# Rotary attention's softmax in halves: subtract, scale and one wide exponential in place of eight narrow ones

## What was changed

VectorE subtracts the maxima from the scores of a half as it reads them from PSUM, and writes the differences to `p_sc` in SBUF; GpSimd multiplies them in place by `q_rms`; ScalarE takes one exponential of 512 columns in place. The bias tiles are gone. The next block's scores now wait for the subtraction in place of the exponentials. The subtraction also waits for the transposes of the block before last, which shares its half of `p_sc`. The order of calls on each engine stays as it was.

```diff
-            def exp_bias(n, h):
+            def exp_scale(n, h):
 
                 c, j = divmod(n, CHUNK_BLOCKS)
                 pool.wait_ge(q_rms_ready, c + 1)
                 pool.wait_ge(max_ready, 2 * n + h + 1)
-                tt(p_neg[:, n % 2, some_heads(h)], p_max[:, n % 2, some_heads(h)],
-                   q_neg[c][:, j * HEADS:(j + 1) * HEADS][:, some_heads(h)], ALU.mult).then_inc(neg_ready, 1)
+                below = p_sc[:, n % 2, half_cols(h)].rearrange("p (q s) -> p q s", s=SEQ)
+                scale = q_rms[c][:, j * HEADS:(j + 1) * HEADS][:, some_heads(h)]
+                tt(below, below, scale.unsqueeze(2).to_broadcast([P, HEADS // 2, SEQ]), ALU.mult).then_inc(neg_ready, 1)
...
                 if n > 0:
-                    pe.wait_ge(e_ready, 2 * (n - 1) + h + 1)
+                    pe.wait_ge(max_ready, 2 * (n - 1) + h + 1)
...
             def softmax_exp(n, h):
 
-                c, j = divmod(n, CHUNK_BLOCKS)
                 act.wait_ge(neg_ready, 2 * n + h + 1)
-                for q in range(HEADS // 2):
-                    at = h * HEADS // 2 + q
-                    ins = go(p_sc[:, n % 2, at * SEQ:(at + 1) * SEQ], score_ps[h][:, q * SEQ:(q + 1) * SEQ],
-                             ACT.Exp, bias=p_neg[:, n % 2, at:at + 1],
-                             scale=q_rms[c][:, j * HEADS + at:j * HEADS + at + 1])
-                ins.then_inc(e_ready, 1)
+                go(p_sc[:, n % 2, half_cols(h)], p_sc[:, n % 2, half_cols(h)], ACT.Exp).then_inc(e_ready, 1)
...
-                ts(q_neg[c][:], q_rms[c][:], -1.0, None, ALU.mult).then_inc(q_rms_ready, 1)
+                dve.sem_inc(q_rms_ready, 1)
 
             def scores_max(n, h):
                 dve.wait_ge(scores_done, 2 * n + h + 1)
-                vec.tensor_reduce(p_max[:, n % 2, some_heads(h)], score_ps[h][:].rearrange("p (q s) -> p q s", s=SEQ),
-                                  AX_X, ALU.max).then_inc(max_ready, 1)
+                wait_if(dve, pT_done, 2 * (n - 1))
+                scores = score_ps[h][:].rearrange("p (q s) -> p q s", s=SEQ)
+                order(vec.tensor_reduce(p_max[:, n % 2, some_heads(h)], scores, AX_X, ALU.max))
+                order.wait()
+                tt(p_sc[:, n % 2, half_cols(h)].rearrange("p (q s) -> p q s", s=SEQ), scores,
+                   p_max[:, n % 2, some_heads(h)].unsqueeze(2).to_broadcast([P, HEADS // 2, SEQ]),
+                   ALU.subtract).then_inc(max_ready, 1)
```

More of the change, by code:

```diff
@@ L303, in build @@
         q_rms = per_chunk("q_rms", [P, CHUNK_BLOCKS * HEADS])
-        q_neg = per_chunk("q_neg", [P, CHUNK_BLOCKS * HEADS])
         p_max = sb("p_max", [P, 2, HEADS])
-        p_neg = sb("p_neg", [P, 2, HEADS])
         p_sum = sb("p_sum", [P, 2, HEADS])
@@ L433, in some_heads, with half_cols @@
             return slice(half * HEADS // 2, (half + 1) * HEADS // 2)
+        def half_cols(half):
+            return slice(half * PAIR_COLS, (half + 1) * PAIR_COLS)
         y_halves = (slice(0, 2 * ROWS), slice(2 * ROWS, P))
@@ L670, in _ @@
             root("lat1", 1)
-            exp_bias(0, 0)
-            exp_bias(0, 1)
+            exp_scale(0, 0)
+            exp_scale(0, 1)
             root("lat2", 1)
-            exp_bias(1, 0)
-            exp_bias(1, 1)
+            exp_scale(1, 0)
+            exp_scale(1, 1)
             softmax_divide(0)
@@ L687, in _ @@
             softmax_divide(1)
[L688 to L691, removed]
+            exp_scale(2, 0)
+            exp_scale(2, 1)
+            exp_scale(3, 0)
+            exp_scale(3, 1)
             softmax_divide(2)
```

## What the kernel has to compute

```python
q = _rmsnorm(_rope(q), q_norm_w)          # 16 heads
k = _rmsnorm(_rope(k), k_norm_w)          # one head, shared
scores = jnp.einsum('bqgtd,bqgsd->bqgts', q, k) * scale
scores = jnp.where(mask[None, None, None], scores, NEG)
attn = jax.nn.softmax(scores, axis=-1)    # rows of 64
out = jnp.einsum('bqgts,bqgsd->bqgtd', attn, v)
...
return out @ wo.T
```

## The kernel as it stood

| | |
|---|---|
| time, median of 3 runs | 322.87 us (320.48 to 323.68) |
| profiled execution | 322.31 us; span of its slowest core 320.5 us |
| busy share of the span | PE 94%, DVE 71%, ACT 56%, POOL 46% |
| stretch 250 to 262 us | PE 11.95, DVE 10.37, ACT 7.84, POOL 1.64 us busy |
| stretch 262 to 277 us | PE 14.63, DVE 12.62, ACT 7.93, POOL 11.33 us busy |
| stretch 277 to 297 us | PE 15.32, DVE 13.24, ACT 14.97, POOL 6.49 us busy |

### Profiler output for the unedited kernel

One profiled execution on the slowest core, in us unless ns is written; L12 is line 12 of the kernel. 1 busy time (PEld: TensorE's weight loads), 2 busy tenths in 40 slices (PEclk: granted clock), 3 DMA queues, 4 the chain that ended last, 5 costly groups with the idle time before them and its releaser, 6 DMA issues.

```text
span 320.5 us, 6138 instructions; the slowest of 8 cores (311.0 to 320.5 us)
## 1 busy us (share of the span) xinstructions
PE 300.1 (94%) x2243; PEld 241.7 (75%) x2243; DVE 228.3 (71%) x550; ACT 178.9 (56%) x396; POOL 147.7 (46%) x215
## 2 busy tenths in 40 slices
PE   8599999999989999999999998999999999797893
PEld 6498989898979898889998885446457767565782
DVE  2637575878789787766576798268876697857685
ACT  1367676767666767685767762112133396295350
POOL 4006467868676666635565463011243247324321
PEclk9899999999999999999999998599999599989687
DMA  6981000000000000000000000000000000000000
GB/s 124 294 246 49 2 2 0 3 0 2 0 0 3 0 3 0 0 2 0 2 2 2 0 1 2 0 2 0 2 0 2 2 2 0 2 2 0 3 0 18
DMA packets 4139, 6.21 MB, mean 19 GB/s; under 512 B 1642, under 2 KB 2880, under 8 KB 3854
## 3 DMA queue, kind: packets, MB, share of 16 engines
q1 hardware_dynamic: 4110, 5.83, 6.7%
HBM read 5.69 MB, written 0.13 MB: 18 GB/s over the span
## 4 chain that ended last, share of the span: by engine, by line
PE 60%; DVE 18%; ACT 9%; issue 6%; POOL 3%; DMA 2%; SPq 1%; POOLq 0%; DVEq 0%; ACTq 0%
PE bank L738 10%; PE bank L740 10%; PE bank L920 6%; PE bank L754 5%; PE bank L725 4%; PE bank L752 3%; PE bank L751 3%; ACT ah_h L1275 3%; PE bank L912 3%; ACT h_sb L1268 2%; DMA pT<-in_w_blocks_dram 2%; DVE y_hl L1559 2%; PE bank L716 2%; DVE ah_l L1566 2%; DVE prod L1577 2%
## 5 line engine op out<-in xcount | busy, mean ns | idle before, releaser
L1566 DVE TENSOR_TENSOR ah_l<-bank,ah_h 128x450 fp32r<-128x450 f32 (+1 forms) x88 | 53.6, 609 | 45.2 <-ACT ah_h L1275 44.3
L522 POOL TENSOR_TENSOR prod<-prod,abar 128x450 f32<-128x450 f32 (+1 forms) x44 | 45.9, 1043 | 77.0 <-ACT prod L1283 77.0
L1275 ACT ACTIVATE ah_h<-bank 128x450 fp32r<-128x450 f32 (+1 forms) x88 | 47.1, 535 | 46.9 <-PE bank L740 46.4
L738 PE MATMUL bank<-mix,h_sb 128*128 128x150 f32 x336 | 72.6, 297 | 0.0
L740 PE MATMUL bank<-mix,h_sb 97*128 97x150 f32 x336 | 70.7, 291 | 0.0
L738 PEld LDWEIGHTS bank<-mix,h_sb 128*128 128x128 f32 x336 | 56.7, 191 | 5.9 <-ACT h_sb L1268 1.4
L740 PEld LDWEIGHTS bank<-mix,h_sb 97*128 97x128 f32 x336 | 53.8, 191 | 0.0
L1268 ACT ACTIVATE h_sb<-bank 128x512 f32<-128x512 f32 (+1 forms) x86 | 49.7, 595 | 3.8 <-PE bank L725 1.6
L530 POOL TENSOR_TENSOR prod<-prod 128x444 f32<-128x444 f32 x41 | 40.1, 979 | 6.2 <-POOL prod L522 0.5
L725 PE MATMUL bank<-w_hl,y_hl 128*128 128x512 f32 (+1 forms) x86 | 38.0, 446 | 3.6 <-DVE y_hl L1559 3.6
L751 PE MATMUL bank<-ah_h,w_h 128*128 128x450 f32 (+1 forms) x88 | 36.3, 412 | 0.1
(11 more groups left out here) (260 smaller groups left out, 523.8 us busy)
## 6 DMA issues: line engine op xcount, KB each, us to landing
lat_w<-in_lat_w_dram SPq DMA_DIRECT2D x1, 1024.0 KB, 7.3
vw<-in_q_w_dram SPq DMA_DIRECT2D x1, 1024.0 KB, 8.4
rows<-in_rows_dram SPq DMA_DIRECT2D x1, 516.0 KB, 6.5
pT<-in_w_blocks_dram SPq DMA_DIRECT2D x2, 256.0 KB, 6.0
vw<-in_e_w_dram SPq DMA_DIRECT2D x1, 512.0 KB, 8.7
x_t<-in_x_dram SPq DMA_DIRECT2D x1, 281.2 KB, 6.6
p_sc<-in_mask_dram SPq DMA_DIRECT2D x1, 256.0 KB, 8.5
e_w<-in_e_w_dram SPq DMA_DIRECT2D x1, 256.0 KB, 8.6
```

Source lines behind the costliest of these rows:

```text
L522: ins = tt(nodes, nodes, abar[:].unsqueeze(1).to_broadcast([CH, width // V, V]), ALU.mult)
L738: mm(ah_ps[pair][:, at:at + 2 * V], h0_sb[:, u % 2, 0, chans], mix[:, 0], start=(q == 0), stop=False, skip_group_check=True)
L1275: go(ah_h[:, pair, 0:width], ah_ps[pair][:, 0:width], ACT.Copy).then_inc(ah_high, 1)
L1566: tt(ah_l[:, pair, 0:width], ah_ps[pair][:, 0:width], ah_h[:, pair, 0:width].bitcast(F32), ALU.subtract).then_inc(ah_ready, 1)
```

## Expected

The prediction took in-order queues on VectorE, ScalarE, GpSimd and TensorE to hold the kernel, not TensorE alone. It summed 322.9 + 3 (first two blocks) + 1.5 (last two) = 327.4, and predicted 327.0 us, 80% range 322.5 to 331.5.

## Measured

Change in run time: +2.1%.

The changed kernel takes 327.81 us (327.40 to 328.55, 4 runs) against 322.50 us before (320.48 to 323.68, 4 runs): 1.021 times as long, 95% interval 1.017 to 1.025. The profiled execution took 327.4 us, its slowest core spanned 325.6 us.

The account below looks back on a forecast made before the run.

Parts of the forecast that it names:

- central claim: Around the change, in-order queues on several engines hold the kernel; VectorE gets 5.5 us more and GpSimd 6 us more.
- ScalarE's saving: Softmax exponentials: ScalarE gains 8 x 1.8 = 14 us, but it has idle time here.
- the strongest way to the other side: Exponential train of 4.85 us on the chain and score banks free earlier shorten it more than queues add: about 320 us.
- The price of each step: Per half block: VectorE subtraction about 0.69 us, GpSimd multiply of 512 columns about 0.95 us, one exponential about 0.6 us.
- A half's own latency: Per half block nearly the same: 2.6 us before, 2.25 us plus three handovers after.
- First two blocks: Blocks 0 and 1: GpSimd's root and divide wait behind new work, about 3 us, part swallowed by rope chain's idle gaps.
- The root's part: GpSimd's root falls behind the second scaling, about 3 us later, delaying the next chunk's rows, their transposes and the queries.
- The stall of small VectorE steps: GpSimd's multiplies may stall small VectorE steps, like the 1.83 us step beside the divide (0.19 us elsewhere).
- Last two blocks: Block 3's second scaling, waiting for a max and a subtraction of 0.69 us each, stands ahead of GpSimd's divide: 1.5 us.
- The sum: Whole kernel: 322.9 + 3 + 1.5 = 327.4 us, with 327.0 us then predicted.

## Review

### Why the prediction was right in direction and time, and where it missed

**What the change costs, and the main cause.** The prediction said slower, 327.0 us; the kernel took 327.81 us against 322.50. Its central claim was that the new VectorE and GpSimd work delays whatever stands behind it in their in-order queues. That holds, and it is the main cause of the slowdown: with all of the change's work kept and only the order changed (on GpSimd a root and two divides ahead of multiplies, on VectorE two copies ahead of a maximum and a subtraction), the kernel took 320.47 us, 0.995 times the kernel before (322.27 us beside it). The softmax runs in two stretches, from the first 1/rms to the second norms (blocks 0 and 1, beside the queries of chunk 1) and from the second 1/rms to the rows of the experts (blocks 2 and 3). They had grown by 8.0 us together on the median core, and 5.5 of these were gone, of which about 1 us was TensorE's lower clock that came with the delay. The other 2.5 us stay with the added work; in that kernel they were in large part paid back by TensorE's upper clock in the experts (24.1 instead of 25.8 us), which isn't a repair of the change. The same two orders were not tried without the change. From the rows of the kernel before up to 0.8 us of the first and 0.6 us of the second could have been had there too, an estimate; that leaves about 4 of the 5.5 us to the change's own delay.

**ScalarE's saving was worth nothing: right.** With only the wide exponential (no subtraction, no 1/rms factor) the kernel took 321.28 us against 321.53 before, a ratio of 1.002 (0.997 to 1.007). That also answers the first half of the strongest way to the other side, that the 4.85 us train of exponentials stood on the chain: it stood there, but the slowest core took as long without it. Its second half, the score banks that come free earlier, was not measured alone; the stretches grew all the same.

**The price of each step: right.** The subtraction took 0.69 us as forecast, the multiply 1.04 us (forecast 0.95), the exponential 0.63 us (0.6). A half's own latency was forecast to stay nearly the same, at 2.25 us and three handovers behind the maxima; from the start of the first maxima, themselves 0.69 us, to the end of the first exponential it took 3.3 us (250.93 to 254.20).

**First two blocks: right mechanism, half the size.** The forecast was about 3 us, from the root and the divide behind the multiplies; the stretch grew by 5.9 us on the median core. The root's part came as forecast: on the slowest cores it started 6.9 us after the first 1/rms was ready, instead of 3.8. What was undersized is the sum: the root's delay and the divide's own were counted as one of about 3 us, partly swallowed by idle gaps of the rope chain, and in the trace they follow each other. VectorE waited 1.01 us for the root and TensorE stood idle for 2.79 us, so the scores of block 1's second half, which TensorE makes in order behind the late rows, started 3.0 us later; they took 1.98 us instead of 1.09; and then a subtraction of 0.7 us and a multiply of 1.04 us (in place of a product of 0.20 us) stood ahead of the divide. The key sum behind the divide started 16.5 us after the first 1/rms instead of 11.3, 5.2 us later. From there to the second norms the rope sums took 8.2 us on the slowest core of both kernels, so their gaps swallowed none of it. With GpSimd's order changed the key sum started at 13.4 us, which alone took the stretch from 25.4 to 21.6 us.

**TensorE's clock in that stretch: in no term.** With idle matmuls in TensorE's gap the scores took 1.09 us on all cores, yet the kernel took 327.49 us, as the lower clock came back behind them on six cores. The two cores with a granted clock of 1.00 took 24.2 us for the stretch, against 19.4 before and 24.4 to 27.5 in the changed kernel. So 4.8 us come from the new work and what waits behind it, and 0.2 to 3.3 us, by core, from the lower clock.

**The stall of small VectorE steps: right.** The step beside the first multiply took 1.32 us, and 0.53 us with the multiply left out. The Trainium skill, "SBUF — State Buffer", section "SBUF: two separate sides", says of the port pair that VectorE, in a two-port mode or with two SBUF inputs, shares with GpSimd that it is "an **exclusive lock**, not a bandwidth split". The trace agrees: the step ended at 253.59, right behind the multiply, which ran from 252.50 to 253.54.

**Last two blocks: near in size by luck, wrong wait.** The forecast was 1.5 us to the end, from the multiply in front of the divide; the stretch grew by 2.1 us. With GpSimd's order changed it gave back only 0.4 us; with the two value copies ahead of the second half's maxima and subtraction it gave back 1.4 us, and TensorE's transposes, 3.7 us behind the second 1/rms in the changed kernel and 2.2 before, started at 2.4. The path that counts is VectorE's subtractions, then the copies, then TensorE's transposes and the next scores, which TensorE makes in order. I had the copies in no term.

**The sum: near by luck.** 322.9 + 3 + 1.5 = 327.4 (the forecast of 327.0 takes off 0.4 more for which it gives no row) was near the measured time although the two stretches grew by 8.0 us and not 4.5. The mean over the cores rose by 6.5 us in the profiled executions: 5.9 and 1.8 in the stretches, less 0.4 ahead of them, 0.2 in the root and 0.6 in the experts. The slowest core, which sets the metric, rose by 5.1 us, since the profiled slowest core reached the softmax at 250.8 us, 2.0 us earlier than that of before. Against the larger groups of runs of the kernel before (321.53 and 322.27 us) the change costs 5.5 to 6.3 us, further from the 4.5 of the forecast. Cores that got to the softmax late (248 us or more) also lost less in the first stretch, 24.4 to 25.0 us against 25.7 to 27.5 on the others. That goes with where the clock fell (granted 0.87 to 0.88 over the stretch on the late cores, 0.76 to 0.87 on the others); why it fell there stays open.

### What to carry to other kernels

When work moves between engines, look first at what stands behind it in the receiving queue: here the eight multiplies of 1.04 us cost the kernel 3.5 us, as a root and a divide that other engines needed stood behind them, and moving these ahead gave 4.2 us back with the multiplies kept. Delays that follow each other in one chain add up; forecast each from where the last one leaves it. An exponential train on the chain of work is no proof of a saving; ask which other wait ends at nearly the same time. Re-order the receiving queues together with such a move, and judge it by stretches, as the clock in a later stage can hide or double the effect.

### What the runs showed of the hardware

- A delay of 1 to 3 us in one queue can go with another clock of TensorE far behind it: with copies moved by a few instructions, the experts took 24.0 us instead of 25.2 on the mean of the cores. Expert matmuls were slow on 1 of 8 cores with the move, and on 5 of 8 without it; with GpSimd's order changed too, on none of 8 with the move and on 5 of 8 without it. Each is one profiled execution. On most cores with slow ones the granted clock over the experts was 0.79, on nearly all others 1.00.
- With idle matmuls in one gap the scores behind it took 1.09 us on all cores, instead of 1.50 to 1.98 us on six, but the stretch as a whole nearly kept its length (25.0 us against 25.4). The Trainium skill, "TensorE: Matmul & The Clock Gate", section "Part 1: The HAM clock gate", says that the gate is set by how busy TensorE has been recently; the traces agree in the main: in the changed kernel the scores were slow behind an idle 2.79 us, and the idle matmuls made them fast. But two cores of the changed kernel had them fast behind an idle 2.55 and 2.58 us, and with the idle matmuls one had them fast behind 3.37 us, so the length of the last gap alone doesn't tell.
- On GpSimd a product of 512 columns in place in SBUF takes 1.04 us; VectorE's subtraction of the same size, from PSUM, takes 0.69 us.
